# Loading VectorE's index registers twenty at a time, once for each block of five groups, in the fused stage of a two-layer graph network

## What was changed

The registers of VectorE that hold the windows' numbers were loaded at the head of each group, four of them, before the product. Now there are twenty such registers. They are loaded once for each block, at the end of its last group, after `add(back, 3, ...)` and before `weigh`, and they hold the windows of the block that is summed next. At the head of the next block all twenty are taken as values, of which each group uses its four.

```diff
@@ -1967,7 +1967,11 @@
                 @block.vector
                 def _(dve):
-                    windows = StepTiles(dve, wtab, "r1", U, NW)
+                    windows = [dve.alloc_register(f"r1_{j}") for j in range(BS)]
+
+                    def load_windows(b):
+                        dve.reg_load(windows, wtab[:, bass.ds(b * BS, BS)])
+
                     consts = Chain(dve, s_edge)
@@ -2122,8 +2126,10 @@
                         for i in range(BG):
                             g = BG * u + i
                             back, _, adds, _, _ = steps_of(u, r, k, i, BACK)
+                            if adds and i == 0:
+                                all_at = [dve.snap(v, min_val=0, max_val=NW - 1) for v in windows]
                             if adds:
-                                at = windows.load(back)
+                                at = all_at[i * U:(i + 1) * U]
                             if k < NBLK:
                                 product(g)
                             if adds and i == 0 and k > 2:
@@ -2149,6 +2155,8 @@
                             nodes(u, r, k, i)
                             if adds:
                                 add(back, 3, at[3])
+                            if i == BG - 1 and 1 <= k <= NBLK:
+                                load_windows(u - 1)
                             weigh(u, r, k, i)
```

## What the kernel has to compute

```python
xl = (x @ Wl).reshape(n, H, D)                  # n = 3125 nodes, H = 4 heads, D = 64
xr = (x @ Wr).reshape(n, H, D)
msg = xl[src] + xr[dst]                         # 50000 edges and the self loops
act = jnp.where(msg > 0, msg, NEG_SLOPE * msg)
e = jnp.einsum('ehd,hd->eh', act, att)
m = jax.ops.segment_max(e, dst, num_segments=n)
p = jnp.exp(e - m[dst])
denom = jax.ops.segment_sum(p, dst, num_segments=n)
alpha = p / (denom[dst] + 1e-16)
out = jax.ops.segment_sum(alpha[..., None] * xl[src], dst, num_segments=n)
return out.reshape(n, HID) @ W_up
```

## Where the time went without the edit

| | before |
|---|---|
| median of 3 runs | 2129.37 us (2125.68 to 2130.01) |
| the profiled execution's own time | 2122.01 us |
| its span | 2120.3 us |
| TensorE busy | 1774.1 us (84%) |
| VectorE busy | 1589.0 us (75%) |
| ScalarE busy | 1180.0 us (56%) |
| GpSimd busy | 1063.2 us (50%) |

### One profiled run, no edit

One profiled execution on the slowest core, in us unless ns is written; L12 is line 12 of the kernel. 1 busy time (PEld: TensorE's weight loads), 2 busy tenths in 40 slices (PEclk: granted clock), 3 DMA queues, 4 the chain that ended last, 5 costly groups with the idle time before them and its releaser, 6 DMA issues. The chain is left out here.

```text
span 2120.3 us, 51811 instructions
## 1 busy us (share of the span) xinstructions
PE 1774.1 (84%) x12291; PEld 1144.3 (54%) x12291; DVE 1589.0 (75%) x4358; ACT 1180.0 (56%) x4251; POOL 1063.2 (50%) x1564
## 2 busy tenths in 40 slices
PE   4899999995888888888875997688788888888598
PEld 3555555542566656666554776355555555555443
DVE  5677777748576666666667996588898888889677
ACT  2200000023677777777765774277777777777766
POOL 1122222220777777777760111777776666765050
PEclk9999999998899999999997999899999999999699
DMA  8454544320999999999989995665555555554567
GB/s 326 136 106 109 108 107 108 100 65 20 356 360 353 360 353 359 357 357 354 360 309 301 335 326 171 185 174 160 155 159 147 142 152 150 154 147 115 103 209 261
DMA packets 209851, 456.26 MB, mean 215 GB/s; under 512 B 41915, under 2 KB 111288, under 8 KB 209648
## 3 DMA queue, kind: packets, MB, share of 16 engines
q0 software_dynamic: 90000, 281.90, 39.2%
q1 hardware_dynamic: 89008, 144.64, 22.5%
q10 hardware_dynamic: 30672, 27.93, 6.3%
HBM read 419.97 MB, written 47.44 MB: 220 GB/s over the span
## 5 line engine op out<-in xcount | busy, mean ns | idle before, releaser
L161 POOL DMA_INDIRECT ring<-xl_table,isrc x440 | 448.6, 1020 | 180.2 <-issue 125.7
L1270 ACT ACTIVATE wone<-onehot,w 128x64 f32<-128x64 f32 x1760 | 432.3, 334 | 149.4 <-DVE onehot L1316 147.5
L1287 PE MATMUL banks<-w_sb,wone 128*64 128x256 f32 x2368 | 317.0, 394 | 75.6 <-DMA w_sb<-xp_table,isrc 47.3
L995 PE MATMUL banks<-w_sb,acc 128*128 128x512 f32 x736 | 341.9, 603 | 0.0
L161 POOL DMA_INDIRECT w_sb<-xp_table,isrc x296 | 296.6, 1002 | 90.4 <-issue 48.0
L1845 ACT ACTIVATE w<-ring,pw 128x64 f32<-128x64 f32 x1320 | 325.5, 334 | 0.0
L1312 DVE TENSOR_TENSOR acc<-banks,acc 128x512 f32 x440 | 304.3, 692 | 0.0
L1892 PE MATMUL banks<-ring,ident 128*128 128x260 f32 x880 | 264.1, 425 | 0.0
L1287 PEld LDWEIGHTS banks<-w_sb,wone 128*64 128x64 f32 x2368 | 163.8, 137 | 124.3 <-issue 43.4
L1952 PE MATMUL banks<-w,acc 128*64 128x132 f32 x1760 | 135.5, 300 | 91.4 <-DVE w L2115 85.8
L1311 DVE TENSOR_TENSOR zacc<-banks,zacc 64x9 f32 x440 | 69.7, 158 | 186.9 <-PE banks L1290 170.7
(11 more groups left out here) (338 smaller groups left out, 2865.7 us busy)
## 6 DMA issues: line engine op xcount, KB each, us to landing
acc<-xr_table SPq DMA_DIRECT2D x440, 66.0 KB
lt_bc<-local_dst ACTq DMA_DIRECT2D x110, 128.0 KB, 3.7
w<-acc SPq DMA_DIRECT2D x100, 128.0 KB, 4.7
x_table<-y POOLq DMA_DIRECT2D x25, 512.0 KB, 7.4
acc<-x_table SPq DMA_DIRECT2D x25, 512.0 KB, 3.6
low_bc<-src_low ACTq DMA_DIRECT2D x98, 128.0 KB, 4.3
acc<-in_x SPq DMA_DIRECT2D x12, 1024.0 KB, 14.1
xp_table<-xp_st SPq DMA_DIRECT2D x24, 512.0 KB
```

Of the source, the lines that this page charges most:

```text
L161: return self.pool.indirect_dma_start(out, None, table, bass.IndirectOffsetOnAxis(ap=idx, axis=0), bounds_check=self.bound, oob_is_err=False)
L995: last = nc.tensor.matmul(psum[:, 2 * r + i], xT_all[:, u, k, :], w_sb[:, k, i * 512:(i + 1) * 512], start=(k == 0), stop=(k == KD - 1))
L1270: last = nc.scalar.activation(wone[:, s, j, h, :], onehot[:, s, j, :], ACT.Copy, scale=w9[:, bass.ds(g * U + j, 1), h:h + 1].rearrange("p ...
L1287: nc.tensor.matmul(psum[WN * a:WN * (a + 1), j, k * C:(k + 1) * C], wone[:, s, j, h, :], slots[r][:, j, h * C:(h + 1) * C], start=True, st ...
```

## Expected

VectorE was taken to bound the fused stage. Per block, 1.25 us saved less 0.8 for the load left 0.45, 10 us over 22 blocks, 8 after small losses: from 2129 to 2121 us, range 2107 to 2140.

## Timing with the edit

The edit hardly moved the run time (+0.28%).

The changed kernel took 2132.6 us, median of 32 runs (2126.98 to 2137.34), and the kernel before 2125.88 us, median of 32 runs beside them (2120.13 to 2133.45). The ratio is 1.0028 with a 95% interval of 1.0021 to 1.0036: slower by 6 to 7 us, where 8 us less than 2129 was forecast. The time lies inside the stated range of 2107 to 2140 us, but the kernel got slower, to which 0.18 was given. The profiled execution of the changed kernel took 2131.66 us, with a span of 2130.0 us.

A forecast was written before the change was run, and what follows sets the result against it.

The forecast's parts named there:

- VectorE sets the pace of the stage, and the product's gap is the load of registers: Fused stage: VectorE is busiest; its waits ahead of the product, 38.9 us in 525, come mostly from loading four registers.
- One load of twenty costs about 1.0 us, of which 0.8 show: Between a block's last sum and last weighing: mostly fixed price, about 1.0 us, with about 0.20 us covered by work.
- a price by the register: Rival, same place: twenty cost about 2.5 us, 23 us more in all, time 2152 us; slower was given 0.18.
- All five products of a block start sooner: Head of each group: without the load each product starts some 0.25 us sooner, 1.25 us a block, 27 us at most.
- The gaps where the loop turns back stay: Where the program's loop turns back: two gaps of 3.54 and 2.08 us are instruction delivery and remain.
- A little is lost where ScalarE or TensorE come late: Where ScalarE's self logits or TensorE then come late: part of the 10 us saving is lost, leaving 8 us.

## Looking back

### Why the prediction was wrong

The prediction set 1.25 us saved in a block, five products that each start 0.25 us sooner, against 0.8 us for one load of twenty.

**VectorE sets the pace of the stage, and the product's gap is the load of registers: right.** With the load away from the head of the groups, the product started 0.33 us after the start of the weighing in place of 0.60, 0.27 us sooner, where 0.25 was said. Idle time of VectorE alone was moved in every run, and every run's time followed it.

**One load of twenty costs about 1.0 us, of which 0.8 show: wrong, and this is the larger part of the miss.** The guess spread the 0.59 us seen for four registers mostly over a fixed part. Measured, twenty take 1.53 us from the start of the instruction ahead, and with four loaded in the same place it was 0.52 us. Split evenly that is 0.063 us for each register and 0.27 fixed, so that of the 1.53 us about 1.26 go by the register: the fixed part does not outweigh the rest. As 0.21 us passed there anyway, 1.32 us show and not 0.8. With four registers loaded once a block in place of twenty (the other sixteen keep old numbers, so most sums go to wrong windows, with the same amount of work) the kernel took 2107.17 us, ratio 0.9925 to the kernel before, against 1.0028 for the changed kernel. **The main cause of the slowdown is the length of the load of twenty, in a place where only 0.21 us of work cover it: its sixteen further registers cost about 1.0 us a block and 22 us in all.** The rival that the prediction named, a price by the register, was nearer in mechanism, but it was put at 2.5 us for twenty, and so at 2152 us.

**All five products of a block start sooner: wrong for one in five.** The product at the head of a block starts 0.76 us after the weighing, before 0.70. Two costs took the place of the load. The twenty values are taken from the registers there: taken four at a time in each group, the 0.76 fell to 0.35 and the kernel took 2118.91 us (ratio 0.9974), though more than half of what this won came where the loop turns back. And with the load moved away from the place just ahead of the weighing the same head took 0.59 us. A likely reason, which no run isolates, is that behind the load less of the work on the values lies under the weighing.

The sum with these terms is 1.32 + 0.06 - 4 x 0.27 = 0.30 us a block on the slower side, where the prediction had 1.25 - 0.8 = 0.45 us saved. Of the 0.75 us between them the load makes 0.52 us and the products, which save 1.02 us and not 1.25, make 0.23. With the load's term alone corrected, the block would come out 0.07 us slower, so it took both for the measured size. Over fifteen blocks of the loop the traces show 444.00 us before and 448.35 after, 0.29 us a block. The whole time differs by 6.7 us between the medians, and 22 x 0.30 is 6.6. That closeness is partly luck: the terms that the sum leaves out, up to 3 us in these fifteen blocks, cancel.

**The gaps where the loop turns back stay: right for this change and no more.** At the product they were 4.44 to 5.62 us at five turns before and 4.56 to 4.61 us after. Over the other versions they went from 2.86 us (values taken by group) to 6.10 us (five loads of four), though the amount of work in the loop is the same. That these gaps are instruction delivery, as the prediction says, no run here shows. The Trainium skill (Runtime: NRT & Kernel Launch, "Instruction fetch mechanics") says that a taken branch whose target isn't in the fetched pages stalls until they are; gaps of this size within the loop at each turn and at no other place agree with it, but no run took the loop away.

**A little is lost where ScalarE or TensorE come late: right for ScalarE, wrong for TensorE, and not what decided.** From 1405 to 1930 us VectorE waited 3.0 us more for ScalarE than before, at the turns, where the wait ahead of the scan went from 0.40 to about 1.0 us. It waited 7.4 us less for TensorE. Both are in the trace only, and no run tells them apart.

What the saving is worth when little of it is given back was shown by moving the load. The load of twenty behind the 1.21 us reduction made 2105.81 us (ratio 0.9915), and five loads of four behind the five reductions 2102.41 us (ratio 0.9903): the same registers and more loads, but under a long instruction.

### What to carry to other kernels

In this kernel a load of registers ran beside the vector instruction that was started just ahead of it, and stalled the engine by what it was longer than that instruction. So place it first and count it second: behind the longest instruction of the round, 1.21 us here, loads of four were free, and putting them together into one load of twenty made it stick out. When a price for n items is to be taken from a smaller case, work out both the fixed and the proportional split, since here the sign of the result lay between them.

### What the runs showed of the hardware

- Loading registers of VectorE's sequencer from a table in the on-chip memory took 0.52 us for four and 1.53 us for twenty, from the start of the instruction ahead to the start of the next: about 0.27 us and 0.063 us for each register, if it grows evenly between these two lengths. The Trainium skill (Runtime: NRT & Kernel Launch, "Instruction fetch mechanics") gives about 200 ns per register for the runtime's loads from HBM; for the load here, from another memory, the runs show a third of that.
- The start of the load follows the start of the instruction ahead closely: 1.53 us behind one of 0.29 us, 1.56 us behind one of 1.21 us. Another section of the skill (Advanced Engine Details and Errata, "Engine Queue Depths") gives VectorE a queue of 8 instructions. In this stream no lead of that kind was there to cover a load.
- Taking twenty loaded registers as values at once, and not four in each group, cost 0.41 us at the head of a block with the load just ahead of it (0.76 against 0.35 us), though it stands in no row of the profile. With the load away the head took 0.59 us, against 0.33 in a group that takes no values.
- The product's gap at the turn of the loop differed by up to 3.2 us between versions (2.86 to 6.10 us) with changes in the register instructions alone. Its cause wasn't isolated.
